# Counting behind each row of sum matmuls in a graph and expert kernel, with the first chunk's small work moved a step

## The diff under test

The stream of units is now spread over any number of steps. TensorE's `sums` counts behind each row, in 49 steps, and signals the slot's end ahead of the last row's units; ScalarE and VectorE keep their 17 steps. In the first chunk of the expert stage GpSimd's last two of four weight splits wait until the first rows are normalised, the chunk's own transposed weights and bias come behind step 1 instead of step 0, and most of the preparation of the second chunk comes one step later.

```diff
-        def stream(slot, per_pair, ahead):
-            for i in range(2 * per_pair * slot // SPR, 2 * per_pair * (slot + 1) // SPR):
+        def stream(at, steps, per_pair, ahead):
+            for i in range(2 * per_pair * at // steps, 2 * per_pair * (at + 1) // steps):
                 yield divmod(i + ahead, per_pair)
...
+        def wait_first(prev):
+            return 1 if prev is None else 0
...
             for e in range(LATE_W):
                 pool.wait_ge(w_hi, e + 1)
+                if e >= 2:
+                    pool.wait_ge(xn2_ready, 1)
                 hi, lo = w_split[e]
...
-                if nxt is not None:
+                if prev is None:
                     if e == 1:
-                        prep_rows(nxt)
-                    if e == 3:
-                        prep_exp(nxt)
-                    if e == 4:
-                        prep_wt(nxt)
-                if prev is None:
-                    if e == 0:
                         prep_wt(cur)
...
+                if nxt is not None:
+                    if e == 1 + wait_first(prev):
+                        prep_rows(nxt)
+                    if e == 3 + wait_first(prev):
+                        prep_exp(nxt)
+                    if e == 4 + wait_first(prev):
+                        prep_wt(nxt)
...
-                last.then_inc(sum_ps, 1)
+                    if r == n - 1:
+                        last.then_inc(sum_ps, 1)
+                    for later, u in stream(first + r, NHI, NU, AHEAD):
+                        if 2 * known(q) + 2 + later < NPAIR:
+                            count(2 * q + 2 + later, u)
...
                     sums(q, par, slot, tiles)
-                    for later, u in stream(slot, NU, AHEAD):
-                        if 2 * known(q) + 2 + later < NPAIR:
-                            count(2 * q + 2 + later, u)
...
-                if prev is None and e == 0:
+                if prev is None and e == 1:
                     prep_wt(cur)
                     prep_bias(cur)
                 if nxt is not None:
-                    if e == 1:
+                    if e == 1 + wait_first(prev):
                         prep_tp(nxt)
-                    if e == 2:
+                    if e == 2 + wait_first(prev):
                         prep_route(nxt)
-                    if e == 4:
+                    if e == 4 + wait_first(prev):
                         prep_wt(nxt)
-                    if e == 5:
+                    if e == 5 + wait_first(prev):
                         prep_bias(nxt)
...
                 rest(1, cur, e)
+                if prev is None and e == 1:
+                    dve.wait_ge(y_read, 4)
+                    prep_bias(cur)
+                    dve.wait_ge(bias_read, 2)
...
-                if prev is None and e == 0:
-                    prep_bias(cur)
-                    dve.wait_ge(bias_read, 2)
```

More of the change, by code:

```diff
@@ L795, in body @@
                         widen(2 * q + 4, 0)
-                    for later, u in stream(slot, NU, AHEAD):
+                    for later, u in stream(slot, SPR, NU, AHEAD):
                         if 2 * known(q) + 2 + later < NPAIR:
@@ L1535, in body @@
                     take_sum(q, par, slot)
-                    for later, op in stream(slot, HOT_OPS * NCG, hot_ahead):
+                    for later, op in stream(slot, SPR, HOT_OPS * NCG, hot_ahead):
                         if 2 * known(q) + 2 + later < NPAIR:
```

## The computation

```python
neigh = x[col]                                   # 200,000 edges, rows of 256
w = sigmoid(relu(neigh @ W1 + b1) @ W2 + b2)     # depends on the neighbour alone
num = segment_sum(neigh * w, row, N_NODES)
den = segment_sum(w, row, N_NODES)
x = x + where(den > 0, num / max(den, 1e-12), 0)  # neigh from layernorm(x)
f = layernorm(x)
p = softmax(f @ Wr + br)                          # 8 experts, all computed
h = relu(bn(f @ W1[e] + b1[e])); h = relu(bn(h @ W2[e] + b2[e]))
x = x + sum_e p[:, e] * (h @ Wo[e] + bo[e])
```

## Baseline

| what | before |
|---|---|
| median of 3 runs | 1974.88 us (1973.51 to 1975.84) |
| the profiled execution | 1974.34 us, span 1972.4 us |
| PE busy | 1721.0 us (87%) |
| DVE busy | 1314.3 us (67%) |
| ACT busy | 1115.8 us (57%) |
| POOL busy | 132.4 us (7%) |
| chain that ended last | PE 76%, ACT 8%, DVE 6%, issue 4% |
| granted TensorE clock, mean | 0.955 |

### Its profile

One profiled execution on the slowest core, in us unless ns is written; L12 is line 12 of the kernel. 1 busy time (PEld: TensorE's weight loads), 2 busy tenths in 40 slices (PEclk: granted clock), 3 DMA queues, 4 the chain that ended last, 5 costly groups with the idle time before them and its releaser, 6 DMA issues.

```text
span 1972.4 us, 37260 instructions
## 1 busy us (share of the span) xinstructions
PE 1721.0 (87%) x13554; PEld 1472.7 (75%) x13554; DVE 1314.3 (67%) x2669; ACT 1115.8 (57%) x2030; POOL 132.4 (7%) x127
## 2 busy tenths in 40 slices
PE   0754788888888888888887899999999999999998
PEld 0533577677677677677776899988888888888887
DVE  5967777677677677677766777785555555555554
ACT  5645644454354354444442777767666676666665
POOL 4674000000000000000002000000000000000000
PEclk9775699999999999999998999999999999999999
DMA  6553736445454454554646010110000000000000
GB/s 203 157 175 105 132 76 119 92 92 117 78 106 102 82 116 88 95 117 84 122 80 180 12 30 30 32 37 12 12 1 12 11 12 1 11 12 1 12 11 11
DMA packets 364936, 137.06 MB, mean 69 GB/s; under 512 B 322711, under 2 KB 360655, under 8 KB 364780
## 3 DMA queue, kind: packets, MB, share of 16 engines
q1 hardware_dynamic: 359180, 118.31, 27.7%
q0 software_dynamic: 5600, 16.44, 2.7%
HBM read 43.10 MB, written 12.92 MB: 28 GB/s over the span
## 4 chain that ended last, share of the span: by engine, by line
PE 76%; ACT 8%; DVE 6%; issue 4%; POOL 3%; DMA 2%; SPq 1%; ACTq 0%; DVEq 0%
PE psum L984 26%; PE psum L1064 26%; PE psum L1078 14%; PE psum L967 8%; ACT counts L762 6%; POOL win L604 2%; DMA x_sb<-in_x_dram 1%; POOL blk_i L596 1%; ACT vring L776 1%; DVE h_lo L1560 1%; PE psum L1002 1%; DVE hot_lo L1408 1%; DVE acc L1441 0%; PE psum L1033 0%; DVE stats L1225 0%
## 5 line engine op out<-in xcount | busy, mean ns | idle before, releaser
L762 ACT ACTIVATE counts<-psum 128x392 bf16<-128x392 f32 x800 | 357.4, 495 | 443.7 <-PE psum L967 432.5
L984 PE MATMUL psum<-vring,turned 128*128 128x258 f16 x4102 | 523.6, 278 | 28.5 <-issue 17.5
L1560 DVE TENSOR_TENSOR h_lo<-relu_out,h_hi 128x512 fp32r<-128x512 f32 (+1 forms) x416 | 272.2, 659 | 324.9 <-ACT h_hi L844 322.8
L842 ACT ACTIVATE relu_out<-psum,bn_cols 128x512 f32<-128x512 f32 (+1 forms) x416 | 314.3, 755 | 285.2 <-PE psum L1064 284.8
L984 PEld LDWEIGHTS psum<-vring,turned 128*128 128x128 bf16 x4102 | 396.6, 99 | 92.9 <-issue 22.8
L1420 DVE TENSOR_TENSOR acc<-acc,psum 128x774 f32<-128x774 f32 (+1 forms) x221 | 204.6, 928 | 255.5 <-PE psum L984 254.9
L967 PE MATMUL psum<-hot_hi,hot_lo 128*128 128x98 bf16 x3200 | 249.0, 214 | 105.7 <-ACT counts L762 95.2
L844 ACT ACTIVATE h_hi<-psum,bn_cols 128x512 fp32r<-128x512 f32 (+1 forms) x416 | 312.1, 750 | 0.0
L967 PEld LDWEIGHTS psum<-hot_hi,hot_lo 128*128 128x128 bf16 x3200 | 180.7, 100 | 169.2 <-ACT counts L762 126.0
L1408 DVE TENSOR_TENSOR hot_lo<-wide_lo,iota_lo 128x1024 bf16<-128x1024 bf16 x400 | 273.4, 683 | 3.7 <-PE psum L967 2.0
L1408 DVE TENSOR_TENSOR hot_hi<-wide_hi,iota_hi 128x800 bf16<-128x800 bf16 x400 | 226.9, 567 | 0.0
(11 more groups left out here) (172 smaller groups left out, 1755.0 us busy)
## 6 DMA issues: line engine op xcount, KB each, us to landing
values_scratch<-vs SPq DMA_DIRECT2D x7, 906.5 KB, 5.1
x_sb<-in_x_dram SPq DMA_DIRECT2D x7, 896.0 KB, 9.6
vring<-values_scratch SPq DMA_DIRECT2D x12, 516.0 KB, 3.8
xn<-in_x_dram SPq DMA_DIRECT2D x10, 512.0 KB, 3.8
out_dram<-acc SPq DMA_DIRECT2D x10, 512.0 KB, 3.0
turned<-counts SPq DMA_TRANSPOSE x293, 2.7
w_raw<-in_L_ffn_W_dram SPq DMA_DIRECT2D x16, 256.0 KB, 4.5
w_raw<-in_L_ffn_Wo_dram SPq DMA_DIRECT2D x8, 256.0 KB, 6.3
```

The costliest lines, as they stand in the source:

```text
L762: act.activation(counts[par][:, :, u * UC:(u + 1) * UC], src, ACT.Copy).then_inc(cnt_ps_free, 1)
L842: act.activation(relu_out[layer][m][:, 0:n * P], psum[:, 2 * layer + m, 0:n * P], ACT.Relu, bias=shift, scale=scale)
L984: last = pe.matmul(psum[:, 2 + SUM_N * ((slot + par) % 2) + r, 0:VW], turned_of(tile, par, first + r), vring[par][:, tile, half * VW:(half ...
L1560: dve.tensor_tensor(h[1][:, m, 0:n * P], relu_out[l][m][:, 0:n * P], h[0][:, m, 0:n * P].bitcast(f32), ALU.subtract).then_inc(h_ready[l], 1)
```

## Timing with the edit

Run time went down by 1.5%.

The kernel takes 1946.05 us after the change (median; 1945.79 to 1946.69) against 1975.36 us before: a ratio of 0.9853, 95% interval 0.9836 to 0.987. The forecast was 1923 us, 1893 to 1952.

What follows compares the result with a forecast made beforehand. The prediction took TensorE to set the pace of the sum and count stage, with waits for ScalarE to remove. Its terms, 79.9 - 15 - 17 + 4 = 52 us, gave 1923 us, range 1893 to 1952.

Steps and rivals of the forecast that it cites:

- the wait for ScalarE goes: Sum and count stage: TensorE's waits until ScalarE empties a count bank, 79.9 us, should nearly all go.
- this wait is worth 79.9 us: Sum and count stage: TensorE's waits for ScalarE to empty count banks, entered in the sum as 79.9 us of gain.
- VectorE has room: Sum and count stage: VectorE, busy 105.6 of 150 us, has room for a round shorter by a tenth.
- its way to a slower time: Switches cost 0.2 us or more and VectorE's late hot columns stop TensorE; about 1985 us, chance of slower 0.06.
- switching between sums and counts costs 17 us: TensorE, sum and count stage: 32 more switch pairs a round, some eleven rounds, half of 0.1 us each real: 17 us lost.
- ScalarE's other pieces stall TensorE, 15 us: Sum and count stage: ScalarE's list widening and value scaling between counts will stall TensorE; 15 us lost.
- the first bias a step later brings 4 us: First chunk of the expert stage: the first bias, waiting 3.43 us for ScalarE, should not wait; 4 us gained.
- The forecast of 52 us: Whole kernel: total gain, 79.9 - 15 - 17 + 4 = 52 us, so 1923 us.

## Review

### Why the prediction was right in direction and short in its terms

**The main cause.** Counting behind each row removes TensorE's stops for ScalarE, and that is worth far more than forecast: with the one-hot columns made one group earlier the same change brings the kernel to 1834.5 us, 0.9294 of the time before. As it stands it brings 29 us, because TensorE now stops for VectorE instead: 99.1 us of waits for one-hot columns that VectorE writes only behind its next add of sums. That is the cause of the shortfall: with the columns spread over rows the wait fell to 8.5 us and the time to 1849.6 us, with one more group of lead the wait was gone; the same lead without the change moved nothing (ratio 0.9991). That the time still fell inside the forecast's range, 1893 to 1952 us, is luck: two errors partly cancelled.

**That the wait for ScalarE goes.** Right: 79.9 us before, 2.5 us after.

**That this wait is worth 79.9 us.** Too small. The table of waits held 192 stops of about 0.41 us, one for each slot. The slot gave up twice that: 4.19 us for four units before, 3.39 us for the same work with nothing to wait for. The matmuls' idle time leaves out the second, shorter stop and part of the first. The weight loads ahead of them (PEld) show both, in the slot of before and on its page:

```profile
608.33 0.20 PEld L967 LDWEIGHTS psum<-hot_hi,hot_lo 128*128 128x128 bf16 x4 [0.56 <-ACT counts L762]
...
608.72 0.20 PEld L967 LDWEIGHTS psum<-hot_hi,hot_lo 128*128 128x128 bf16 x4 [0.19 <-ACT counts L762]
```

```profile
L967 PEld LDWEIGHTS psum<-hot_hi,hot_lo 128*128 128x128 bf16 x3200 | 180.7, 100 | 169.2 <-ACT counts L762 126.0
```

They stood still for ScalarE for 0.75 of the 0.80 us in this slot, and for 126.0 us in all. The pace of the slot against its parts showed more of it too (4.19 us, of which 2.7 sums and 0.8 counts), and the prediction took the smaller number.

**That VectorE has room.** This step failed. VectorE was busy 105.6 of 150 us, and it had room indeed: with earlier columns it did 127.3 of 150. But room is an average. What TensorE needs is one group of columns at one moment, and VectorE does its work in order: the add of a slot, then columns. Units moved ahead within a slot, and 3/49 of a round is more than 1/17, so the lead shrank until the columns came last. The prediction named late columns only in its way to a slower time, and its sum held nothing for them. Slots with the full stop take about 5 us, slots without any 3.4.

**That switching between sums and counts costs 17 us.** Wrong: no run shows such a cost. A row of eight sums and one unit takes 1.07 us, when eight sums alone go at 0.9 us and the four matmuls of a unit at 0.18. The 0.1 us that looked like switching in the slot of before was the rest of the stops: 2.68 us of sums and four units at 0.18 make 3.40 us, the pace of a slot without stops.

**That ScalarE's other pieces stall TensorE, 15 us.** The change shows 2.5 us, as TensorE stood still for VectorE meanwhile. With the columns one group earlier it is 16.3 us: the size was sound, for a kernel that this change did not yet make. Of the two pieces that the prediction named only the scaling of values stalls TensorE in the rounds, 1.28 us in each; the widening of lists does not.

**That the first bias a step later brings 4 us.** The amount fits by luck (with the counting by rows alone the profiled execution was 3.8 us longer than with the whole change), the place does not. The 3.43 us stop ahead of the bias shrank to 1.45 us, but TensorE's stops for VectorE's low parts grew from 1.4 to 3.5 us in the first 112 us of the expert layers, and from the first expert layer to the end the span moved by 0.3 us. Most of the gain is in the last round before it, where GpSimd's two splits no longer hold up VectorE. With the counting by rows alone a three-column operation there took 3.06 us and TensorE stopped for 6.96 us behind it; with the whole change it was 0.16 and 3.78 us.

**The account.** The stops for ScalarE and the small moves were worth about 139 us together (1 - 0.9294 of 1972 us), the stops for VectorE took back about 110 (0.9853 - 0.9294 of it), and 29 remain. The idle time ahead of the counts' weight loads gives the second figure too: 174.9 us after the change and 65.0 us with the columns one group earlier, 109.9 us apart. The forecast of 52 us was two errors that partly cancel: a gain put at less than its size, and a loss that was not in the sum.

### What to carry to other kernels

When a consumer is made finer, recount its producer's lead at every step: how many items the consumer has asked for, and how many the producer has written by then, given what it must do first. A low busy share says only that the producer could be in time, not that it will be. And price a stop by the pace of the loop against that of its parts, not by the matmuls' idle time in a table of waits; here the idle time of the weight loads came much nearer.

### What the runs showed of the hardware

Changing between sums and counts cost TensorE nothing that these traces show. With the columns one group earlier, a row with two units takes 1.25 us (601.60 to 602.85) and a row with one 1.07 us (602.85 to 603.92), so that four count matmuls, each with weights of its own, cost 0.18 us. That leaves 0.89 us for the eight sums of the row, the same as in the kernel before, where 24 sums ran without a change (2.68 us).

An operation of VectorE stood still beside GpSimd. With the splits in their old place, a multiplication of 128x3 elements, both inputs in SBUF, that began at 1040.21 us ended at 1043.27 us, and the second of GpSimd's two splits at 1043.25 us. The Trainium skill (SBUF — State Buffer, "SBUF: two separate sides") states that the two engines share a pair of ports as an exclusive lock, held for a whole instruction, also against a VectorE operation with two SBUF inputs when GpSimd reads SBUF. By that rule such an operation waits for the rest of a split however little it reads; the trace agrees, with 3.06 us beside the splits and 0.16 us without them. An add with one input in PSUM took 0.96 us beside the first split (1038.44 us), as it does without GpSimd.
